# A Perceiver block with a top-4 expert layer: where the residual rows are kept, and what the lists' padding rows do

## The chip, the cores and the metric

The kernel runs on 1 core of one Trainium2 chip. The metric is the device time of one execution in microseconds, lower is better. Every time below is of the kernel before.

## The reference

16 sequences of 64 rows of 512 numbers (1024 rows in all) go through cross attention, self attention and an expert layer. Each adds to the rows that came in.

```python
x = x + _L0_xattn_ref(_layernorm(x, axis=-1), ctx_2048, mask_BxS2_bk0)
x = x + _L0_attn_ref(_layernorm(x, axis=-1), L0_attn_w_q, L0_attn_w_k, L0_attn_w_v, L0_attn_w_o)
x = x + _L0_ffn_ref(_layernorm(x, axis=-1), L0_ffn_gate_w, L0_ffn_Wg, ...)

# in _L0_ffn_ref: 32 experts, 4 of them for each row
logits = x2d @ gate_w.T
_, sel = jax.lax.top_k(jax.nn.sigmoid(logits), TOP_K)
w = take_along_axis(softmax(logits), sel); w = w / w.sum(axis=-1, keepdims=True)
large = sum over experts e of  w[t, e] * ((silu(x @ Wg[e]) * (x @ Wu[e])) @ Wd[e])
small = the same with the 16 pair weights cWg, cWu, cWd at sel // 2
return large + 0.05 * small
```

In the text "x2" is x after the second line, and "xn" its layernorm, the expert layer's input. The output is x2 plus the experts' rows.

With these inputs the router makes 4096 choices. An expert gets between 42 and 264 rows. The last ones in the order of execution get 121 (expert 28), 142 (29), 105 (30) and 150 (31) rows. One expert, the ninth, has more than 208: 264, so 56 of its rows are left over for an overflow block of 128 list entries.

## The kernel before

**First stage (to about 285 us).** Eight tiles of 128 rows pass through both attentions. For each tile SyncE (`store_rows`) stores x2 into `acc_dram` (the trace's x_scratch) and xn into `xn_dram` (xn_scratch). Per tile, GpSimd's `scatter` writes the row numbers and weights of the choices into `list_dram`, which has one region for each expert. Before that the whole `list_dram` is filled with pads: entries with weight 0 whose row number lies in 1024 to 1279. The pads' numbers are made by an iota on GpSimd and one operation on VectorE (line 1260); SyncE waits for it (`lists_empty`) ahead of the store of the pads.

`acc_dram` has 1024 + 256 rows. The 256 spare rows behind the real ones are where pads are added. GpSimd fills them with zeros by four stores (line 560), counted on the semaphore `added`; from then on every wait on `added` starts at ZEROED = 64.

**Second stage (from about 289 us).** The 32 experts follow one another. An expert always works on 208 list entries: a first block of 128 and a second one of 80 (CAP2), pads included.

- SyncE loads the weights and two copies of the list's part: `idx` for the gather, `back` for the add.
- GpSimd (`gather_rows`) fetches the rows of xn in two indirect DMAs, 128 and 80 entries. Its `bounds_check` of 1023 makes it leave pads out.
- TensorE transposes them (lines 886 and 887), and does gate, up, pair and down products (lines 912, 924, 950). ScalarE and VectorE split operands in a high and a low part, and apply silu and the multiplication.
- ScalarE (line 1132, first block) and VectorE (line 1481, second block) scale the result by the list's weights into `y_sb`, of which there are two. In both engines `y_out(x)` first waits until the adds of expert x - 2 have landed (`added`).
- GpSimd (`add_rows`) adds the 128 and the 80 rows to `acc_dram` by two indirect DMAs with `compute_op=ALU.add` (line 611). They have no bound. It first waits until the adds of the expert before have landed, since rows of two experts can be the same.

GpSimd's order is: gather for the expert three ahead, then the adds of the expert before.

**Overflow.** SyncE's `block_c` loads the list entries and the weights again. Its adds wait for all 64 adds of the experts, and so does VectorE's scaling at line 1517. Ahead of that VectorE copies the transposed rows (`xn1T`, line 1507), behind `y_out` of expert 31 in its queue; TensorE's products of this block (lines 981 and 987) wait for that copy.

**End.** GpSimd waits for the adds and signals `y_complete`. SyncE then copies the first 1024 rows of `acc_dram` into the output and waits for it:

```python
sp.wait_ge(y_complete, 1)
sp.dma_start(of, acc_dram[0:B * S, :]).then_inc(out_stored, DMA)
sp.wait_ge(out_stored, DMA)
```

Of the kernel before, what the change touches and what calls it, by code (L numbers as in the profile page):

```python
# [13 lines left out]
F32 = mybir.dt.float32  # L14
# [5 lines left out]
ALU = mybir.AluOpType  # L20
# [3 lines left out]
P = 128  # L24
# [24 lines left out]
def perceiver_moe(nc, x, ctx_in, mask, w_q, w_k, w_v, w_o, gate_w, Wg, Wu, Wd, cWg, cWu, cWd, out):  # L49
# [13 lines left out]
    REGION = CAP + OVB * P  # L63
    LISTW = -(-E * REGION // P)
    KMAX = most_blocks(E, B * S, TOPK * B * S)
    SPARE = 256
    STEP = P // 2
    ZEROED = SPARE // STEP * DMA
    CAP2 = CAP - P
    XS_SCALE = float(D) ** -0.5  # L70
    SS_SCALE = float(HD) ** -0.5
    assert BT == 2 and T % 2 == 0 and H * S == 1024 and E * REGION == LISTW * P and CI == P and F2 == 64
    assert B * S % SPARE == 0 and CAP <= SPARE and ZEROED > 2 * DMA

    mask = mask.bitcast(U8)
    xf = x.rearrange("b s d -> (b s) d")
# [2 lines left out]


    xn_dram = nc.dram_tensor("xn_scratch", (B * S, D), F32, kind="Internal").ap()
    acc_dram = nc.dram_tensor("x2_scratch", (B * S + SPARE, D), F32, kind="Internal").ap()
    mark_dram = nc.dram_tensor("mark_scratch", (DMA, 1), F32, kind="Internal").ap()
    list_dram = nc.dram_tensor("list_scratch", (E * REGION, 2), I32, kind="Internal").ap()

    with ExitStack() as stack:
# [182 lines left out]
        sv = {n: sem(n) for n in sc_names}  # L269

        y_complete = sem("y_complete")
        out_stored = sem("out_stored")
        empty = sb("empty", [P, LISTW, 2], I32)


# [99 lines left out]
        def _(sp):  # L375
# [34 lines left out]

            def store_rows(x):
                sp.wait_ge(sig["x2_done"], x.t + 1 + CREDIT)
                sp.dma_start(acc_dram[bass.ds(x.t * P, P), :], x2[:, x.par, :]).then_inc(x2_stored[x.par], DMA)
                if not (isinstance(x.t, int) and x.t + 2 >= T):
                    load_x(x.ahead(2))
                sp.wait_ge(sig["ln3_done"], x.t + 1 + CREDIT)
                sp.dma_start(xn_dram[bass.ds(x.t * P, P), :], xn3[:, x.par, :]).then_inc(xn_stored[x.par], DMA)
# [95 lines left out]
            overflow(sp, block_c)  # L513

            sp.wait_ge(y_complete, 1)
            sp.dma_start(of, acc_dram[0:B * S, :]).then_inc(out_stored, DMA)
            sp.wait_ge(out_stored, DMA)

        @block.gpsimd
        def _(pool):  # L520
# [12 lines left out]
                                    pattern=[[-1, P]], channel_multiplier=1).then_inc(ident_ready, 1)  # L533
            nc.gpsimd.memset(zrow[:, :], 0.0).then_inc(pool_chain, 1)
            nc.gpsimd.memset(empty[:, :, 1], 0).then_inc(pool_chain, 1)
            nc.gpsimd.iota(empty[:, :, 0], [[1, LISTW]], base=0, channel_multiplier=LISTW).then_inc(pool_chain, 1)
            nc.gpsimd.memset(tri[:, :], 0.0).then_inc(pool_chain, 1)
            nc.gpsimd.memset(ones[:, :], 1.0).then_inc(pool_chain, 1)
            nc.gpsimd.iota(iota_e[:, :], [[1, E]], base=0, channel_multiplier=0,
# [15 lines left out]
                                    pattern=[[-1, P]], channel_multiplier=1).then_inc(pool_chain, 1)  # L555
            pool.wait_ge(pool_chain, 15)
            pool.sem_inc(const_ready, 1)
            power("ln1", 0, 0)
            for n in range(B * S, B * S + SPARE, STEP):
                nc.gpsimd.dma_start(acc_dram[n:n + STEP, :], zrow[0:STEP, :]).then_inc(added, DMA)  # L560
            nc.gpsimd.dma_start(mark_dram, zrow[0:DMA, 0:1]).then_inc(scattered, DMA)

            power("ln2", 1, 0)
            pool.wait_ge(list_zeroed, DMA)
# [27 lines left out]

            for q in xn_stored + x2_stored:
                pool.wait_ge(q, CREDIT * DMA + T // 2 * DMA)
            pool.wait_ge(added, ZEROED)

            def gather(dst, at):
                return nc.gpsimd.indirect_dma_start(dst, None, xn_dram, bass.IndirectOffsetOnAxis(ap=at, axis=0),  # L598
# [9 lines left out]

            def add(src, at):

                return nc.gpsimd.indirect_dma_start(acc_dram, bass.IndirectOffsetOnAxis(ap=at, axis=0), src, None,  # L611
                                                    compute_op=ALU.add)

            def add_rows(x):
                pool.wait_ge(back_loaded[x.ring], (x.round + 1) * DMA)
                pool.wait_ge(sg["y0_done"], x.e + 1 + CREDIT)
                pool.wait_ge(sg["y1_done"], x.e + 1 + CREDIT)
                pool.wait_ge(added, x.e * (2 * DMA) + ZEROED)
                settle(pool)
                add(y_sb[x.par][:, 0, :], back[x.ring][:, 0, 0:1]).then_inc(added, DMA)  # L620
                add(y_sb[x.par][0:CAP2, 1, :], back[x.ring][0:CAP2, 1, 0:1]).then_inc(added, DMA)
# [19 lines left out]

            def add_c(k):
                pool.wait_ge(sv["c_y_done"], k + 1)
                pool.wait_ge(added, k * DMA + ZEROED + E * 2 * DMA)
                settle(pool)
                add(y_sb[0][:, 0, :], idx_c[:, 0:1]).then_inc(added, DMA)
                pool.wait_ge(added, k * DMA + ZEROED + (E * 2 + 1) * DMA)
                pool.sem_inc(sv["c_added"], 1)

            def first_of_c(x):  # L650
# [14 lines left out]
            with pool.If(count > 1):  # L665
                with pool.Fori(1, count) as k:
                    gather_c(k)
                    add_c(k)
            pool.wait_ge(added, ZEROED + E * 2 * DMA)
            pool.sem_inc(y_complete, 1)  # L670

        @block.tensor
# [320 lines left out]
        def _(act):  # L993
# [133 lines left out]

            def y_out(x):
                act.wait_ge(sg["y0_full"], x.e + 1 + CREDIT)
                act.wait_ge(added, x.e * (2 * DMA) + (ZEROED - 2 * DMA))  # L1130
                act.wait_ge(back_loaded[x.ring], (x.round + 1) * DMA)
                nc.scalar.mul(y_sb[x.par][:, 0, :], y_bank[0][:, :], back[x.ring][:, 0, 1:2].bitcast(F32)).then_inc(
                    sg["y0_done"], 1)
# [30 lines left out]
        def _(dve):  # L1164
# [91 lines left out]
            residual1(zero)  # L1256
            dve.wait_ge(const_ready, 1)
            link(v.tensor_copy(run[:, :], base_e[:, :]))

            link(v.tensor_scalar(empty[:, :, 0], empty[:, :, 0], SPARE - 1, B * S, ALU.bitwise_and, ALU.bitwise_or))  # L1260
            dve.sem_inc(lists_empty, 1)
            cp_w("wo", 1, 3)

            def residual2(z):
# [211 lines left out]

            def y_out(x):
                dve.wait_ge(sg["y1_full"], x.e + 1 + CREDIT)
                dve.wait_ge(added, x.e * (2 * DMA) + (ZEROED - 2 * DMA))
                dve.wait_ge(back_loaded[x.ring], (x.round + 1) * DMA)  # L1480
                v.tensor_scalar(y_sb[x.par][:, 1, :], y_bank[1][:, :], back[x.ring][:, 1, 1:2].bitcast(F32), None,
                                ALU.mult).then_inc(sg["y1_done"], 1)
# [22 lines left out]
            def block_c(k):  # L1505
                dve.wait_ge(sv["c_xT_full"], k + 1)
                v.tensor_copy(xn1T[:, :, :], chunks(tp[0], P)).then_inc(sv["c_xT_done"], 1)
                dve.wait_ge(sv["c_silu_done"], k + 1)
                v.tensor_tensor(act_a[:, 0, 0:P], act_g[:, 0, 0:P], g_bank[1][:, 0:P], ALU.mult)
                v.tensor_tensor(act_a[F2:P, 1, 0:P], act_g[F2:P, 1, 0:P], g_bank[0][F2:P, P:2 * P], ALU.mult)  # L1510
                v.scalar_tensor_tensor(out=act_a[:, 2, 0:P], in0=act_g[:, 2, 0:P], scalar=SMALL_SCALE,
                                       in1=g_bank[2][:, P:2 * P], op0=ALU.mult, op1=ALU.mult).then_inc(
                                           sv["c_mul_done"], 1)
                dve.wait_ge(sv["c_y_full"], k + 1)
                dve.wait_ge(sv["c_idx_loaded"], (k + 1) * DMA)
                dve.wait_ge(added, k * DMA + ZEROED + E * 2 * DMA)
                v.tensor_scalar(y_sb[0][:, 0, :], y_bank[0][:, :], idx_c[:, 1:2].bitcast(F32), None,
                                ALU.mult).then_inc(sv["c_y_done"], 1)

# [26 lines left out]
```

## Time and profile before

| | us |
|---|---|
| median of 3 runs | 662.38 (661.44 to 662.5) |
| profiled execution, its own time | 663.67 |
| profiled execution, span from first to last instruction | 661.3 |
| TensorE busy | 571.1 (86%) |
| VectorE busy | 423.0 (64%) |
| GpSimd busy | 257.2 (39%) |

The span is 2.37 us shorter than the profiled execution's own time. The mean granted clock of TensorE is 0.953 of full speed (2.4 GHz); 0.50 in a row is 1.2 GHz.

### The profile page before, as it was taken

What the parts mean: (1) busy time and instruction counts of PE and PEld (TensorE: products, weight loads), DVE (VectorE), ACT (ScalarE), POOL (GpSimd) and SP (SyncE); (2) the same over time, 40 slices, a digit from 0 to 9 for tenths busy, and PEclk for the clock granted to TensorE, in tenths of its full rate; (3) what the DMA queues carried; (4) which work ended last, traced back from release to release, by engine and by line L of the source; (5) the groups of instructions that cost most, each with busy time, mean ns of one, the idle gap of its engine ahead of it and who ended that gap; (6) DMA issues with size and microseconds to landing.
All of it is one profiled execution on the core that took longest, in us unless ns stands there. A gap on an engine that the chain in (4) does not pass through costs nothing.

```text
span 661.3 us, 13930 instructions
## 1 busy us (share of the span) xinstructions
PE 571.1 (86%) x4734; PEld 488.4 (74%) x4735; DVE 423.0 (64%) x841; ACT 282.7 (43%) x464; POOL 257.2 (39%) x211
## 2 busy tenths in 40 slices
PE   4899898989898897309999999999999999899960
PEld 3587584848575765108999999999999998899850
DVE  2655848575766647485887667767878777686510
ACT  1431222323131311205676556756667666566310
POOL 5001030311203030262466656565676564754430
PEclk9999999989998999758999999999999999999985
DMA  8603030304121000537799999889999899977754
GB/s 304 232 1 114 3 116 1 114 0 113 32 81 35 13 33 1 155 86 221 202 234 228 241 265 217 215 187 253 254 234 226 214 228 268 265 195 180 161 75 146
DMA packets 95067, 101.57 MB, mean 154 GB/s; under 512 B 27853, under 2 KB 61645, under 8 KB 95008
## 3 DMA queue, kind: packets, MB, share of 16 engines
q1 hardware_dynamic: 81280, 78.36, 40.0%
q0 software_dynamic: 13760, 22.86, 19.0%
q8 instruction: 16, 0.26, 0.2%
q14 instruction: 11, 0.09, 0.0%
HBM read 87.75 MB, written 21.02 MB: 164 GB/s over the span
## 4 chain that ended last, share of the span: by engine, by line
PE 48%; issue 24%; DVE 9%; DMA 6%; POOL 6%; ACT 4%; SPq 1%; POOLq 0%; ACTq 0%; DVEq 0%
PE bank L950 11%; PE bank L912 10%; PE bank L924 5%; PE pair L924 5%; PE pair L912 5%; POOL list_scratch L573 3%; PE tpair L686 3%; PE bank L713 2%; PE bank L744 2%; DMA ctx_sb<-xn_scratch,idx 2%; PE tpair L886 2%; DMA x_scratch<-ctx_sb,back 1%; POOL x_scratch L611 1%; ACT gu_hi L1087 1%; DVE cgu_lo L1431 1%
## 5 line engine op out<-in xcount | busy, mean ns | idle before, releaser
L611 POOL DMA_INDIRECT x_scratch<-ctx_sb,back x64 | 127.3, 1989 | 115.4 <-DMA x_scratch<-ctx_sb,back 63.2
L523 POOL TENSOR_TENSOR rstd<-vare,neghalf 128x1 f32<-128x1 f32 x24 | 13.6, 566 | 190.5 <-DVE vare L1184 190.2
L598 POOL DMA_INDIRECT ctx_sb<-xn_scratch,idx x64 | 73.6, 1150 | 34.0 <-issue 25.8
L912 PE MATMUL bank<-xT_hi,gu_hi 128*128 128x208 f32 x256 | 72.9, 285 | 2.6 <-DVE probs_buf L1447 2.6
L912 PE MATMUL bank<-xT_hi,gu_lo 128*128 128x208 f32 x256 | 70.6, 276 | 0.0
L912 PE MATMUL bank<-xT_lo,gu_hi 128*128 128x208 f32 x256 | 70.5, 276 | 0.0
L886 PE MATMUL tpair<-ident,ctx_sb 128*128 128x128 f32 x128 | 33.2, 321 | 22.4 <-DMA ctx_sb<-xn_scratch,idx 22.4
L912 PEld LDWEIGHTS bank<-xT_hi,gu_hi 128*128 128x128 f32 x256 | 49.9, 195 | 3.3 <-DVE probs_buf L1447 2.6
L912 PEld LDWEIGHTS bank<-xT_lo,gu_hi 128*128 128x128 f32 x256 | 49.6, 194 | 0.0
L912 PEld LDWEIGHTS bank<-xT_hi,gu_lo 128*128 128x128 f32 x256 | 49.6, 194 | 0.0
L573 POOL DMA_INDIRECT list_scratch<-entry,slot x32 | 31.7, 992 | 40.6 <-DVE slot L1318 30.9
L886 PEld LDWEIGHTS tpair<-ident,ctx_sb 128*128 128x128 f32 x128 | 26.7, 209 | 24.4 <-issue 16.9
L1431 DVE TENSOR_TENSOR dn_lo<-wvT,dn_hi 128x1024 fp32r<-128x1024 f32 x32 | 39.1, 1222 | 4.7 <-ACT cdn_hi L1117 4.4
L1431 DVE TENSOR_TENSOR gu_lo<-wqT,gu_hi 128x1536 fp32r<-128x1536 f32 x16 | 28.1, 1759 | 19.6 <-ACT cgu_hi L1090 19.4
L950 PE MATMUL bank<-dn_hi,aT_hi 128*128 128x512 f32 x98 | 39.1, 399 | 1.1 <-DVE aT_lo L1431 1.1
L1431 DVE TENSOR_TENSOR xT_lo<-tpair,xT_hi 128x832 fp32r<-128x832 f32 x32 | 32.6, 1019 | 11.0 <-ACT xT_hi L1083 11.0
L950 PE MATMUL bank<-dn_lo,aT_hi 128*128 128x512 f32 x98 | 38.4, 391 | 0.0
L1083 ACT CAST xT_hi<-tpair 128x832 fp32r<-128x832 f32 x32 | 27.2, 851 | 22.2 <-PE tpair L887 21.9
L1456 DVE SCALAR_TENSOR_TENSOR probs_buf<-probs_buf,bank 128x416 f32<-128x416 f32 x16 | 9.4, 587 | 42.4 <-ACT probs_buf L1107 42.4
L1107 ACT ACTIVATE probs_buf<-pair 128x416 f32<-128x416 f32 x16 | 8.3, 517 | 63.2 <-PE bank L924 63.2
L912 PE MATMUL pair<-xT_hi,gu_hi 128*128 128x208 f32 x128 | 35.1, 274 | 0.0
L912 PE MATMUL pair<-xT_hi,gu_lo 128*128 128x208 f32 x128 | 35.1, 274 | 0.0
(228 smaller groups left out, 1581.1 us busy)
## 6 DMA issues: line engine op xcount, KB each, us to landing
wvT<-in_L_ffn_Wd_dram SPq DMA_DIRECT2D x33, 256.0 KB, 5.3
wvT<-in_L_ffn_Wd_dram SPq DMA_DIRECT2D x66, 128.0 KB, 6.1
ctx_sb<-in_ctx_dram SPq DMA_DIRECT2D x8, 1024.0 KB, 5.3
wqT<-in_L_ffn_Wg_dram SPq DMA_DIRECT2D x17, 384.0 KB, 3.5
wqT<-in_L_ffn_Wu_dram SPq DMA_DIRECT2D x17, 384.0 KB, 4.4
wkT<-in_L_ffn_Wg_dram SPq DMA_DIRECT2D x16, 384.0 KB
wkT<-in_L_ffn_Wu_dram SPq DMA_DIRECT2D x16, 384.0 KB
woT<-in_L_ffn_cWg_dram SPq DMA_DIRECT2D x17, 256.0 KB, 5.3
```

The source lines that it names most:

```text
L523: nc.gpsimd.tensor_tensor(rstd[:, col:col + 1], vare[:, col:col + 1], neghalf[:, :], ALU.pow).then_inc(sig[f"{n}_rstd"], 1)
L573: nc.gpsimd.indirect_dma_start(list_dram, bass.IndirectOffsetOnAxis(ap=slot[:, x.par, k:k + 1], axis=0), entry[:, x.par, k, :], None).then ...
L598: return nc.gpsimd.indirect_dma_start(dst, None, xn_dram, bass.IndirectOffsetOnAxis(ap=at, axis=0), bounds_check=B * S - 1, oob_is_err=False)
L611: return nc.gpsimd.indirect_dma_start(acc_dram, bass.IndirectOffsetOnAxis(ap=at, axis=0), src, None, compute_op=ALU.add)
L686: last = nc.tensor.transpose(dst, src, ident[0:size, 0:size])
L713: last = nc.tensor.matmul(dst, lhsT[:, c, :], rhs[:, c, :], start=(c == 0), stop=(c == NC - 1))
L886: nc.tensor.transpose(rows_ps[:, c, 0:P], xg[x.par][:, 0, c::NC], ident[:, :])
L912: last = nc.tensor.matmul(dst, lhsT(pw, c), xT[px][:, c, x.par, :], start=(c == 0 and n == 0), stop=(c == NC - 1 and n == 2))
L924: last = nc.tensor.matmul(pair_bank[s], cw[pw][:, s, c, :], xT[px][:, c, :, :].rearrange("p a n -> p (a n)"), start=(c == 0 and n == 0), s ...
L950: last = nc.tensor.matmul(y_bank[blk][:, :], lhsT, rhs, start=(n == 0), stop=(n == len(terms) - 1))
L1083: copy(xT[0][:, :, x.par, :], rows_ps[:, :, 0:CAP]).then_inc(sg["xhi_done"], 1)
L1431: return v.tensor_tensor(dst_of(parts[1]), src, plain(dst_of(parts[0])), ALU.subtract)
```

## The change

x2 rows are stored straight into the output tensor, and the experts' rows are added there. The scratch tensor with its spare rows is gone, and so are the zero stores into them and the copy into the output at the end. All pads get the row number 1024 straight from the iota, and the add has the bound that the gather has, so that pads are left out; the operation on VectorE is gone. The count on `added` starts at 64 as before, now by four stores of 16 numbers of 4 bytes each.

```diff
-    SPARE = 256
-    STEP = P // 2
-    ZEROED = SPARE // STEP * DMA
+    ADDED = 4 * DMA
...
-    acc_dram = nc.dram_tensor("x2_scratch", (B * S + SPARE, D), F32, kind="Internal").ap()
-    mark_dram = nc.dram_tensor("mark_scratch", (DMA, 1), F32, kind="Internal").ap()
+    mark_dram = nc.dram_tensor("mark_scratch", (5, DMA), F32, kind="Internal").ap()
...
-                sp.dma_start(acc_dram[bass.ds(x.t * P, P), :], x2[:, x.par, :]).then_inc(x2_stored[x.par], DMA)
+                sp.dma_start(of[bass.ds(x.t * P, P), :], x2[:, x.par, :]).then_inc(x2_stored[x.par], DMA)
...
             sp.wait_ge(y_complete, 1)
-            sp.dma_start(of, acc_dram[0:B * S, :]).then_inc(out_stored, DMA)
-            sp.wait_ge(out_stored, DMA)
...
-            nc.gpsimd.iota(empty[:, :, 0], [[1, LISTW]], base=0, channel_multiplier=LISTW).then_inc(pool_chain, 1)
+            nc.gpsimd.iota(empty[:, :, 0], [[0, LISTW]], base=B * S, channel_multiplier=0).then_inc(pool_chain, 1)
...
             pool.sem_inc(const_ready, 1)
+            pool.sem_inc(lists_empty, 1)
             power("ln1", 0, 0)
-            for n in range(B * S, B * S + SPARE, STEP):
-                nc.gpsimd.dma_start(acc_dram[n:n + STEP, :], zrow[0:STEP, :]).then_inc(added, DMA)
-            nc.gpsimd.dma_start(mark_dram, zrow[0:DMA, 0:1]).then_inc(scattered, DMA)
+            nc.gpsimd.dma_start(mark_dram[0], zrow[0:DMA, 0:1]).then_inc(scattered, DMA)
+            for n in range(ADDED // DMA):
+                nc.gpsimd.dma_start(mark_dram[1 + n], zrow[0:DMA, 0:1]).then_inc(added, DMA)
...
-                return nc.gpsimd.indirect_dma_start(acc_dram, bass.IndirectOffsetOnAxis(ap=at, axis=0), src, None,
-                                                    compute_op=ALU.add)
+                return nc.gpsimd.indirect_dma_start(of, bass.IndirectOffsetOnAxis(ap=at, axis=0), src, None,
+                                                    bounds_check=B * S - 1, oob_is_err=False, compute_op=ALU.add)
...
-            link(v.tensor_scalar(empty[:, :, 0], empty[:, :, 0], SPARE - 1, B * S, ALU.bitwise_and, ALU.bitwise_or))
-            dve.sem_inc(lists_empty, 1)
```

In all waits on `added` ZEROED is replaced by ADDED, with the same value.

SyncE's queue at the very end of the program, before: the last weight loads of the overflow block, its loop's end, then the copy.

```order
L446 DMA wvT<-in_L_ffn_Wd_dram 128x512
L448 DMA wvT<-in_L_ffn_Wd_dram 64x512 x2
L455 DMA woT<-in_L_ffn_cWd_dram 128x512
L354 REGISTER_ALU
L354 COMPARE_AND_BRANCH
L353 UNCONDITIONAL_BRANCH
L516 DMA out_dram<-x_scratch 32x16384
L86 UNCONDITIONAL_BRANCH
```

The same place after the change, where nothing stands between the loop's end and the last branch.

```order
L441 DMA wvT<-in_L_ffn_Wd_dram 128x512
L443 DMA wvT<-in_L_ffn_Wd_dram 64x512 x2
L450 DMA woT<-in_L_ffn_cWd_dram 128x512
L349 REGISTER_ALU
L349 COMPARE_AND_BRANCH
L348 UNCONDITIONAL_BRANCH
L82 UNCONDITIONAL_BRANCH
```

Only the copy's DMA is gone from SyncE; nothing else moved. VectorE's queue near the start, before, where it ends the first tile's second layernorm and makes the pads' numbers:

```order
L1188 TENSOR_SCALAR xn<-x_in,mv,rstd 128x512
L1258 COPY run<-base_e 128x32
L1260 TENSOR_SCALAR empty<-empty 128x276
L1196 COPY woT<-tpair 128x512 x2
L1196 COPY ctxT_buf<-tpair 128x512
```

After the change the queue goes on without the operation on `empty`:

```order
L1181 TENSOR_SCALAR xn<-x_in,mv,rstd 128x512
L1251 COPY run<-base_e 128x32
L1189 COPY woT<-tpair 128x512 x2
L1189 COPY ctxT_buf<-tpair 128x512
L1174 BN_STATS stat<-x_in 128x6
```

One instruction left this queue; the rest keeps its order.

## Rows read from the trace of the kernel before

**Rows 1.** SyncE's own waits: what waited for what, us in total, times, longest.

```profile
SPq L86 <- DMA out_dram<-x_scratch: 7.6, 1, 7.6
SPq L408 <- DVEq L1261: 7.4, 1, 7.4
```

**Rows 2.** SyncE in order of time, the end: start us, us, engine, line, what.

```profile
652.73 0.61 SPq L516 DMA_DIRECT2D out_dram<-x_scratch  x1
```

**Rows 3.** TensorE by windows: window, us, busy by engine, clock, DMA share, GB/s.

```profile
300.00:600.00 300.00, 295.55 (x1995) 279.06 (x1994) 216.64 (x289) 193.26 (x292) 175.92 (x112) 1.00 0.92 231
```

**Rows 4.** Chain of waits, 628 us to the end: start us, us, what.

```profile
631.79 0.76 DVE ctx_sb L1481
...
634.47 4.32 DMA x_scratch<-ctx_sb,back
...
641.56 4.19 DMA x_scratch<-ctx_sb,back
...
645.77 0.76 DVE ctx_sb L1517
...
647.35 1.56 POOL x_scratch L611
```

**Rows 5.** GpSimd in order of time, adds of experts 29, 30 and 31.

```profile
624.57 1.77 POOL L611 DMA_INDIRECT x_scratch<-ctx_sb,back  x1 [0.30 <-issue]
...
632.61 1.56 POOL L611 DMA_INDIRECT x_scratch<-ctx_sb,back  x1 [6.27 <-DVE ctx_sb L1481]
634.47 1.43 POOL L611 DMA_INDIRECT x_scratch<-ctx_sb,back  x1 [0.30 <-issue]
639.70 1.56 POOL L611 DMA_INDIRECT x_scratch<-ctx_sb,back  x1 [3.80 <-DMA x_scratch<-ctx_sb,back]
641.56 1.43 POOL L611 DMA_INDIRECT x_scratch<-ctx_sb,back  x1 [0.30 <-issue]
```

**Rows 6.** Windows of single transfers: columns as in rows 3.

```profile
634.50:638.50 4.00, 4.00 (x26) 4.00 (x26) 0.00 (x0) 0.00 (x0) 1.40 (x1) 0.66 0.85 111
649.40:651.80 2.40, 0.00 (x0) 0.00 (x0) 0.00 (x0) 0.00 (x0) 0.00 (x0) 0.50 0.86 109
291.40:292.50 1.10, 0.00 (x0) 0.00 (x0) 0.88 (x4) 0.00 (x0) 0.80 (x2) 0.50 0.55 145
```

**Rows 7.** TensorE in order of time around the overflow block.

```profile
629.66 0.64 PE L972 MATMUL tpair<-ident,ctx_sb 128*128 128x128 f32 x4
633.84 3.63 PE L981 MATMUL bank<-xn1T,wqT 128*128 128x128 f32 x16 [3.54 <-DVE xn1T L1507]
...
638.20 1.95 PE L981 MATMUL pair<-xn1T,woT 128*128 128x128 f32 x16
642.29 1.98 PE L987 MATMUL bank<-wvT,probs_buf 128*128 128x512 f32 x4 [2.14 <-DVE probs_buf L1511]
644.11 1.02 PE L987 MATMUL bank<-woT,probs_buf 128*128 128x512 f32 x2
```

**Rows 8.** Granted clock, windows of 0.1 us: columns as in rows 3.

```profile
633.80:633.90 0.10, 0.06 (x1) 0.07 (x1) 0.00 (x0) 0.00 (x0) 0.10 (x1) 0.50 0.00 0
...
647.40:647.50 0.10, 0.00 (x0) 0.00 (x0) 0.00 (x0) 0.00 (x0) 0.10 (x1) 0.65 0.00 0
```

**Rows 9.** Page, DMA queues: GpSimd's queue, packets, MB, share.

```profile
q0 software_dynamic: 13760, 22.86, 19.0%
```

**Rows 10.** GpSimd's groups by form: count, busy us, mean ns, idle before.

```profile
L611 POOL DMA_INDIRECT x_scratch<-ctx_sb,back x64 | 127.3, 1989 | 115.4 <-DMA x_scratch<-ctx_sb,back 63.2 <-DVE ctx_sb L1481 28.4 <-issue 23.8
L598 POOL DMA_INDIRECT ctx_sb<-xn_scratch,idx x64 | 73.6, 1150 | 34.0 <-issue 25.8 <-PE tpair L887 8.1
...
L560 POOL DMA_DIRECT2D x_scratch<-zrow x4 | 2.4, 604 | 0.0
```

**Rows 11.** Chain of waits and GpSimd in order of time: expert 0's second gather.

```profile
291.07 2.18 DMA ctx_sb<-xn_scratch,idx
291.07 0.99 POOL L598 DMA_INDIRECT ctx_sb<-xn_scratch,idx  x1 [0.31 <-issue]
```

**Rows 12.** Chain of waits, and TensorE's waits from 300 to 630 us.

```profile
569.20 6.96 DMA ctx_sb<-xn_scratch,idx
PE tpair L886 <- DMA ctx_sb<-xn_scratch,idx: 2.4, 2, 2.0
```

**Rows 13.** VectorE in order of time, near the start.

```profile
27.04 0.30 DVE L1260 TENSOR_SCALAR empty<-empty 128x276 int32<-128x276 int32 x1
28.09 0.69 DVE L1196 COPY woT<-tpair 128x512 f32<-128x512 f32 x1 [0.74 <-PE tpair L686]
```

More of the change, by code:

```diff
@@ L72, in perceiver_moe @@
     assert BT == 2 and T % 2 == 0 and H * S == 1024 and E * REGION == LISTW * P and CI == P and F2 == 64
-    assert B * S % SPARE == 0 and CAP <= SPARE and ZEROED > 2 * DMA
     mask = mask.bitcast(U8)
@@ L271, in perceiver_moe @@
         y_complete = sem("y_complete")
-        out_stored = sem("out_stored")
         empty = sb("empty", [P, LISTW, 2], I32)
@@ L594, in _ @@
                 pool.wait_ge(q, CREDIT * DMA + T // 2 * DMA)
-            pool.wait_ge(added, ZEROED)
             def gather(dst, at):
@@ L617, in add_rows @@
                 pool.wait_ge(sg["y1_done"], x.e + 1 + CREDIT)
-                pool.wait_ge(added, x.e * (2 * DMA) + ZEROED)
+                pool.wait_ge(added, x.e * (2 * DMA) + ADDED)
                 settle(pool)
@@ L643, in add_c @@
                 pool.wait_ge(sv["c_y_done"], k + 1)
-                pool.wait_ge(added, k * DMA + ZEROED + E * 2 * DMA)
+                pool.wait_ge(added, k * DMA + ADDED + E * 2 * DMA)
                 settle(pool)
                 add(y_sb[0][:, 0, :], idx_c[:, 0:1]).then_inc(added, DMA)
-                pool.wait_ge(added, k * DMA + ZEROED + (E * 2 + 1) * DMA)
+                pool.wait_ge(added, k * DMA + ADDED + (E * 2 + 1) * DMA)
                 pool.sem_inc(sv["c_added"], 1)
@@ L668, in _ @@
                     add_c(k)
-            pool.wait_ge(added, ZEROED + E * 2 * DMA)
+            pool.wait_ge(added, ADDED + E * 2 * DMA)
             pool.sem_inc(y_complete, 1)
@@ L1129, in y_out @@
                 act.wait_ge(sg["y0_full"], x.e + 1 + CREDIT)
-                act.wait_ge(added, x.e * (2 * DMA) + (ZEROED - 2 * DMA))
+                act.wait_ge(added, x.e * (2 * DMA) + (ADDED - 2 * DMA))
                 act.wait_ge(back_loaded[x.ring], (x.round + 1) * DMA)
@@ L1478, in y_out @@
                 dve.wait_ge(sg["y1_full"], x.e + 1 + CREDIT)
-                dve.wait_ge(added, x.e * (2 * DMA) + (ZEROED - 2 * DMA))
+                dve.wait_ge(added, x.e * (2 * DMA) + (ADDED - 2 * DMA))
                 dve.wait_ge(back_loaded[x.ring], (x.round + 1) * DMA)
@@ L1515, in block_c @@
                 dve.wait_ge(sv["c_idx_loaded"], (k + 1) * DMA)
-                dve.wait_ge(added, k * DMA + ZEROED + E * 2 * DMA)
+                dve.wait_ge(added, k * DMA + ADDED + E * 2 * DMA)
                 v.tensor_scalar(y_sb[0][:, 0, :], y_bank[0][:, :], idx_c[:, 1:2].bitcast(F32), None,
```

## The prediction

> **What bounds the kernel now.** I read three views. First the busy times in windows: from 300 to 600 us TensorE is busy for 295.55 of 300 us at full clock, with the DMA engines at 0.92 [rows 3]. So the expert stage is TensorE's, and whatever speeds its transfers up can win at most the 4.45 us that TensorE is idle there. Second the chain of waits at the end: behind 631 us it leaves TensorE and goes through VectorE's scaling, the adds of expert 30, those of expert 31, the scaling of the overflow block and its add [rows 4]. Here time is latency of adds that wait for each other. Third SyncE's own waits: the copy into the output is issued at 652.73 us, when all is added [rows 2], takes 0.61 us to issue, and SyncE then waits 7.6 us for it [rows 1]. Nothing else runs meanwhile.
>
> **The change, part by part.**
>
> *The copy.* It starts at 652.73 and its wait ends at 652.73 + 0.61 + 7.6 = 660.94; the span ends at 661.3, 0.36 later. Without it the 0.36 follow at 652.73 directly: **8.2 us** less. Nothing covers them, and nothing is put in their place; SyncE's queue has only the last branch left.
>
> *Pads that are no longer added.* 32 x 208 + 128 = 6784 list entries are added, 4096 of them rows; 2688 are pads. Does a bound really leave a pad out? GpSimd's queue moved 22.86 MB [rows 9]. The adds are 6784 x 2 KB = 13.89 MB, the zero stores 256 x 2 KB = 0.52, the scatters 0.03. That leaves 8.4 MB for the gathers, which is 4096 x 2 KB: their pads moved no bytes. I expect the same of the adds. What a row costs: the 208 rows of expert 30 kept the 16 DMA engines at 0.85 for 4.0 us, so 0.85 x 4.0 x 16 / 208 = 0.26 us of one engine for a row; the overflow block's 128 rows give 0.86 x 2.4 x 16 / 128 = 0.26 too [rows 6]. Pads cost 2688 x 0.26 / 16 = 44 us of all 16 DMA engines over the run, but TensorE hides nearly all of it. Two places are left.
>
> *Inside the expert stage.* TensorE waits for gathered rows for 2.4 us, once for 2.0, at about 575 us; that gather was issued at 569.20 and took 6.96 us [rows 12], among two experts' weights and the adds ahead of it. An expert has 82 pads on average (2616 / 32), so 82 x 0.26 / 16 = 1.3 us of DMA work is gone ahead of this gather. I take **1.3 us**; the bounds are 0 (the weights were in its way, not the adds) and 2.4 (the whole wait).
>
> *The tail.* Expert 29 has 66 pads, and its adds land last among the overflow block's weight loads: issued until 626.34 [rows 5], released at about 631.7, when VectorE goes on at 631.79 [rows 4]. 66 x 0.26 / 16 = 1.1 us less, so 630.7. That moves VectorE's scaling, its copy of xn1T behind it, and TensorE's products from 633.84 to 632.75 [rows 7]. Now the clock. TensorE's last work ahead of them ended at 629.66 + 0.64 = 630.30, and at 633.80 the clock stood at 1.2 GHz, 3.5 us later [rows 8]; the first 16 products took 3.63 us, where the last 16, back at 2.4 GHz, took 1.95 [rows 7]. With the gap down to 2.45 us I expect the clock to stay up, as it did over the gap from 640.15 to 642.29, behind which four products of 512 columns took 1.98 us, the pace of the two that follow [rows 7]. The 40 products then take 40 x 1.95 / 16 = 4.9 us instead of 6.3 (633.84 to 640.15), so 1.4 us less. TensorE's last result, ready at 645.13, comes 1.1 + 1.4 = 2.5 us earlier, at 642.6.
>
> The adds must keep up with that. The first add of expert 30 began at 632.61 and now begins at 631.5; both are issued in 1.56 + 0.30 + 1.43 = 3.3 us, so until 634.8. The second one is all pads (105 rows). Expert 0's second gather was too (80 rows): it began at 291.07, was issued in 0.99, and landed 2.18 after its begin, 1.2 after its issue [rows 11]. So expert 30 is done at 636.0, instead of 634.47 + 4.32 = 638.8. Expert 31 begins 0.9 later, as 639.70 did after 638.8, at 636.9; it is issued at 640.2. Its 150 rows are 128 and 22; at the pace of before it landed 2.76 us behind its issue (641.56 + 4.19 = 645.75, issue ended 642.99), with all pads it would be 1.2: I take 2.0, so 642.2. The scaling of the overflow block waits for both, 642.6 and 642.2: it starts near 642.75 instead of 645.77 [rows 4]. **3.0 us**. Below: 0, if nothing of this helps; above: the adds' whole gain with no TensorE behind it, 645.77 - 642.2 = 3.6.
>
> *The overflow block's add.* 56 rows instead of 128. Issued by 648.91, it moved data from 649.4 to 651.8 [rows 6]. Spread evenly over the engines, 72 rows less would be 72 x 0.26 / 16 = 1.2 us. Against that: expert 0's first gather, 80 rows of 128 entries, ran for 1.1 us at a share of only 0.55 [rows 6]; at 0.55 x 1.1 x 16 / 80 = 0.12 us for a row an even spread would have taken 5 x 0.12 = 0.6. So the rows that are left are not spread evenly, and an engine may still have its full eight. I take **0**; bounds 0 and 1.2.
>
> The Trainium skill (DMA: Bandwidth & Descriptors, The descriptor swizzle) says that in a transfer to 128 partitions each engine serves eight fixed ones, four neighbours and the four 32 further. The first 56 entries would then leave six engines with eight rows each, and this add as long as before; that is the value I took. By an even spread the sum would be 1.2 us better.
>
> *Issue cost of the bound.* A gather has the bound and takes 1150 ns on GpSimd, an add without it 1989 [rows 10]. Nothing there says that a bound costs; I take 0. Bounds: 0.5 us less for an add (1.56 in quiet down to the quiet gather's 0.99), and, as no row has an add with a bound, no gain or some tenths more.
>
> *The start.* Four zero stores of 604 ns [rows 10] become four short ones: they lie in GpSimd's idle time. VectorE's 0.30 us at line 1260 lies ahead of a wait of 0.74 for TensorE [rows 13]: 0. SyncE no longer waits 7.4 us for it [rows 1], so that the pads' store and the next context load start up to 7.4 us earlier; neither is waited for there: 0. If that cover failed, the 276 KB of pads would be in the way of the wo loads for about 1 us.
>
> **Sum.** 8.2 + 1.3 + 3.0 + 0 = 12.5. The profiled span goes from 661.3 to 648.8, its own time from 663.67 to 651.2. The runs' median is 662.38, 1.29 below the profiled execution: 662.38 - 12.5 = **649.9 us**.
>
> **The rivals.**
>
> *The clock falls all the same.* With a gap of 2.45 us it isn't certain: it also fell at 647.4, only 2.3 us after TensorE's last product [rows 7, 8]. Then only the shift of 1.1 us is left of TensorE's 2.5: its result comes at 644.0, the scaling at 644.2, 1.6 earlier instead of 3.0. 8.2 + 1.3 + 1.6 = 11.1: 651.3 us.
>
> *The pads cost as before.* The change would not do what it says there: an accumulating transfer with a bound might still do each entry's work, or other waits (weights behind which the adds queue) set the tail. The gathers' bytes speak against it. Then 8.2 alone: 654.2 us.
>
> *More is won.* The whole 2.4 in the stage, an even spread in the last add (1.2), shorter issues. 8.2 + 2.4 + 3.0 + 1.2 = 14.8: 647.6 us, down to about 647.
>
> *The bound makes each add's issue long.* This is the way to the other side. Let an add take g more on GpSimd. Five issues lie on the tail's path (experts 30 and 31, overflow): 5g. In the stage GpSimd idles about 3.5 us per expert ahead of the adds (115.4 / 32 [rows 10]), so up to g = 1.75 is hidden there, and beyond it 32 x (2g - 3.5) is lost. From g of about 1.85 on, 5 x 1.85 + 32 x 0.2 = 15.7 outweighs 12.5 and the kernel is slower; at g = 2 it is 10 + 16 - 12.5 = 13.5 over, 676 us. The gather's 1150 ns speaks against.
>
> The skill's same page (Anatomy of one DMA) gives about 2.0 us as fixed cost of any such DMA, mostly the write receipt. By it an add of pads alone would land 0.8 us later than the 1.2 of the row, and the tail would win about 2.2 instead of 3.0: 650.7 us, inside the range.
>
> **How the numbers follow.** Forecast 0.42; clock falls 0.20; pads cost as before 0.15; more is won 0.13; long issues 0.03; the rest (small waits that move) 0.07. The likeliest is 649.9 us. The range of 8 in 10 reaches over the fall of the clock to the copy alone, and down to most of "more is won": 647.3 to 654.4. A measurement of this kernel can tell about 0.2% from no change, 1.3 us; every case but one wins more. Faster 0.95, same 0.02, slower 0.03.
>
> **What the changed profile would show.** No DMA of SyncE behind the overflow block's weights, and the span's end within 0.5 us of the last release. GpSimd's queue at about 22.86 - 5.5 - 0.5 = 16.8 MB. Expert 30's add landing about 1.2 us behind its second issue. TensorE's 16 products after the overflow transposes in 2 us (clock up) or 3.6 (clock down). The overflow add as long as before or 1 us shorter. TensorE's wait for gathered rows in the stage down from 2.4. Wrong would be: the queue's MB unchanged, adds of over 3 us on GpSimd, or a stage in which TensorE idles more than 4.45 us because the transfers' new times collide with the weight loads.

## The result, and the profile after

| | before | after |
|---|---|---|
| median of 20 runs each, us | 661.16 (658.85 to 666.25) | 657.85 (654.43 to 661.25) |
| profiled execution, own time | 663.67 | 655.48 |
| its span | 661.3 | 653.6 |
| mean granted clock of TensorE | 0.953 | 0.959 |

The ratio of the two on record is 0.993, with a 95% interval of [0.991, 0.995]: the changed kernel is faster by 4.6 us, between 3.3 and 6.0 (the medians of the table by themselves are 3.3 apart). I had said 649.9 us, 12.5 less than before. Sign right, size wrong, and 657.85 lies above my range. The two profiled executions are 8.2 us apart because that of before was at the slow end of its kernel's runs and that of after at the fast end of its own. Single runs of one kernel scatter by some 3 us, so below the profiles are used for where a wait is, and the medians for what an edit is worth.

First the head of the page after the change. TensorE's busy time is what it was, the bytes of GpSimd's queue (q0) fell from 22.86 MB [rows 9] to 16.85.

```profile
span 653.6 us, 13994 instructions
...
PE 571.4 (87%) x4734; PEld 489.1 (75%) x4735; DVE 422.0 (65%) x840; ACT 282.5 (43%) x464; POOL 254.3 (39%) x211
...
DMA packets 94955, 93.47 MB, mean 143 GB/s; under 512 B 30589, under 2 KB 64381, under 8 KB 94928
q0 software_dynamic: 13696, 16.85, 13.4%
```

SyncE's own waits after (sum, count, mean of one). The wait of 7.6 us for the copy [rows 1] is gone, and a new one of 2.2 us stands at line 82, the end of the engines' block. The view puts it down to TensorE, which had been done for long; the wait is for all engines, and the one that really came last is GpSimd, as the next view shows.

```profile
SPq L82 <- POOLq L663: 27.9, 1, 27.9
SPq L82 <- PEq L82: 2.2, 1, 2.2
```

What GpSimd does in that time shows in the instructions of line 82 (shortest/median/longest in ns, then first and last begin). Its DRAIN, the last thing it does, takes 2.19 us behind the landing of the last add, and the last instruction of the program comes at 653.6.

```profile
L82 POOLq DRAIN  x1: 2192/2192/2192, 651.2 to 651.2; - x1
L82 SPq EVENT_SEMAPHORE  x1: 17/17/17, 653.6 to 653.6; - x1
```

Before, the same DRAIN was there, begun at 652.8, and lay under the copy:

```profile
L86 POOLq DRAIN  x1: 2196/2196/2196, 652.8 to 652.8; - x1
```

The chain of waits after, in order of time (begin, length, engine, tile, line). The first row is the largest surprise: a weight load of the very start, 14.13 us from issue to landing. From 630.84 on stands the tail that answers to [rows 4].

```profile
6.90 14.13 DMA xn<-in_L_attn_w_k_dram
...
630.84 0.59 DVE ctx_sb L1471
...
632.89 3.17 PE bank L974 x16
636.06 3.20 PE pair L974 x24
...
641.39 2.86 PE bank L980 x6
...
644.47 0.76 DVE ctx_sb L1507
...
646.12 1.55 POOL out_dram L604
```

And the adds of the tail on GpSimd (begin, issue time, tile, and in brackets the idle time ahead), of experts 30, 31 and the overflow block; they answer to [rows 5].

```profile
631.73 1.55 POOL L604 DMA_INDIRECT out_dram<-ctx_sb,back  x1 [5.59 <-DVE ctx_sb L1471]
633.59 1.42 POOL L604 DMA_INDIRECT out_dram<-ctx_sb,back  x1 [0.30 <-issue]
...
638.03 1.55 POOL L604 DMA_INDIRECT out_dram<-ctx_sb,back  x1 [3.02 <-issue]
639.95 1.42 POOL L604 DMA_INDIRECT out_dram<-ctx_sb,back  x1 [0.37 <-issue]
...
646.12 1.55 POOL L604 DMA_INDIRECT out_dram<-ctx_sb,idx_c  x1 [4.75 <-DVE ctx_sb L1507]
```

So three things had to be told apart: what the start lost and to what; what the copy was really worth; and what the pads were worth.

### The profile page after: what moved, and what is told of

It is laid out like the page before. It is cut to its first block, busy times and chain, and to the rows that moved or that the text cites. A ratio compares the mean times of both kernels' runs of the same rounds, so it can differ in the third digit from the quotient of the medians.

```text
span 653.6 us, 13994 instructions
## 1 busy us (share of the span) xinstructions
PE 571.4 (87%) x4734; PEld 489.1 (75%) x4735; DVE 422.0 (65%) x840; ACT 282.5 (43%) x464; POOL 254.3 (39%) x211
## 2 busy tenths in 40 slices
DMA packets 94955, 93.47 MB, mean 143 GB/s; under 512 B 30589, under 2 KB 64381, under 8 KB 94928
## 3 DMA queue, kind: packets, MB, share of 16 engines
q0 software_dynamic: 13696, 16.85, 13.4%
## 4 chain that ended last, share of the span: by engine, by line
PE 50%; issue 26%; DVE 8%; POOL 5%; DMA 5%; ACT 3%; SPq 1%; ACTq 0%; POOLq 0%; DVEq 0%
PE bank L943 12%; PE bank L905 11%; PE bank L917 5%; PE pair L917 5%; PE pair L905 5%; POOL list_scratch L567 3%; DMA xn<-in_L_attn_w_k_dram 2%; PE tpair L879 2%; PE tpair L679 2%; PE bank L706 2%; PE bank L737 2%; POOL rstd L516 1%; PE tpair L880 1%; DVE cgu_lo L1421 1%; ACT gu_hi L1080 1%
## 5 line engine op out<-in xcount | busy, mean ns | idle before, releaser
L604 POOL DMA_INDIRECT out_dram<-ctx_sb,back x64 | 127.7, 1995 | 113.5 <-DMA out_dram<-ctx_sb,back 52.2
L591 POOL DMA_INDIRECT ctx_sb<-xn_scratch,idx x64 | 71.0, 1110 | 34.0 <-issue 25.0
```

Source lines behind the costliest of these rows:

```text
L604: return nc.gpsimd.indirect_dma_start(of, bass.IndirectOffsetOnAxis(ap=at, axis=0), src, None, bounds_check=B * S - 1, oob_is_err=False, c ...
```

## The experiments

Kernels are compared with the kernel before on the same chip; the ratio is in brackets with its 95% interval.

### Both kernels again, and the start of each

Both kernels run as they are.

> The kernel before, unchanged, for a second trace. In the trace of the changed kernel the fourth part of the wk weights landed at 21.0 us instead of before 18.6, and TensorE was 3.8 us behind at 25 us. Theory A (chance: the first loads sometimes stall, in either kernel): this trace may show a start as late as that or not, the two traces of before may differ by some us there. Theory B (the change's four tiny stores of 16 x 4 bytes at 7 to 10 us disturb the loads): this trace has its first second-layernorm power on GpSimd at 25.8 us again, within 0.3. Span 656 to 664 us.

> The changed kernel, unchanged, for a second trace and its spread. Theory B: the wk load is late again, the first second-layernorm power at 29 us or more, and the ratio is near 0.993. Theory A: that power is back at 25.8, while other executions are late. In both the end shows 2.2 us of a drain on GpSimd behind the last signal, which the copy had covered.

Before again: one run, span 660.4. After again: 656.6 against 661.63 us, 0.9927 [0.9901, 0.9952], span 658.1. Windows of 12 to 20 us (length; busy and count of PE, PEld, DVE, ACT, POOL; granted clock, DMA share, GB/s), first of before, then of before again:

```profile
12.00:20.00 8.00, 6.25 (x46) 4.42 (x45) 3.92 (x10) 2.22 (x6) 0.00 (x0) 1.00 1.05 379
```

```profile
12.00:20.00 8.00, 6.24 (x46) 4.40 (x46) 4.13 (x10) 2.16 (x5) 0.00 (x0) 1.00 1.05 384
```

Then of after, and of after again:

```profile
12.00:20.00 8.00, 4.90 (x38) 3.51 (x36) 3.19 (x8) 2.16 (x5) 0.00 (x0) 1.00 1.12 128
```

```profile
12.00:20.00 8.00, 5.52 (x41) 3.89 (x40) 3.18 (x8) 2.75 (x6) 0.00 (x0) 1.00 1.11 135
```

The DMA engines count as busy all the time in all four, but after the change they move a third of the bytes. What the stretch costs I read at one instruction on GpSimd, the power (x to the -0.5) in the first layernorm of the second tile; "the power" below is always this one. It began at 32.34 and 32.01 in the two traces of before, and at 36.18 and 37.93 in the two of after: 3.8 to 5.9 us are lost up to there. In the DMA groups the two loads of wk into xn land 7.8 us after their issue in before and 11.1 in after (medians), and among TensorE's waits of the first 60 us after the change stands one that before does not have:

```profile
PE tpair L679 <- DMA xn<-in_L_attn_w_k_dram: 3.1, 1, 3.1
```

This is GpSimd's queue in those first microseconds. One store of this kind was there before too (at 9.38 us); the four of line 555 are new:

```profile
7.05 0.77 POOL L553 DMA_DIRECT2D mark_scratch<-zrow  x1
7.81 1.94 POOL L555 DMA_DIRECT2D mark_scratch<-zrow  x4
```

### The changed kernel with the scratch tensor and the copy put back

```diff
-                sp.dma_start(of[bass.ds(x.t * P, P), :], x2[:, x.par, :]).then_inc(x2_stored[x.par], DMA)
+                sp.dma_start(acc_dram[bass.ds(x.t * P, P), :], x2[:, x.par, :]).then_inc(x2_stored[x.par], DMA)
...
             sp.wait_ge(y_complete, 1)
+            sp.dma_start(of, acc_dram[:, :]).then_inc(out_stored, DMA)
+            sp.wait_ge(out_stored, DMA)
```

The adds go to `acc_dram` too.

> The changed kernel with the scratch tensor and the copy into the output put back; pads are still left out by the bound. Theory of the parts: the copy costs its 8.2 us less the 2.2 us drain it covers, so this is 6.0 us slower than the changed kernel, about 2 us slower than before if theory B holds (the late start of 3 to 4 us, less 1.2 in the tail and little in the stage), and 1 to 2 us faster than before if theory A holds. Rival (the copy is worth its full 8.2 us): 8 us slower than the changed kernel.

Measured: 665.09 us, 1.0047 [1.0018, 1.0075]. So what is left of the change when the copy stays is a loss of 3.1 us [1.2, 5.0], though the pads are left out. Its span ends 14.1 us after the last add's begin; before that is 13.95 and 14.09, after 7.48 and 7.39. By the traces the end of the kernel is therefore worth 6.6 to 6.7 us. By the runs, it is 1.0047 against 0.9927 for the kernel without the copy: 8.0 us, give or take 2.6, which holds 6.7 and my 8.2 alike. A second pair below differs in the copy alone, the pads alone (0.9965) against the wide stores (0.983): 8.9 us, give or take 2.8, where the ends of the two traces differ by 6.4. So the size of 6.6 rests on the traces; the runs lean to a larger one and don't settle it.

### The same DRAIN, begun earlier

GpSimd no longer waits for the last add to land; SyncE does, ahead of its own end.

```diff
                 add(y_sb[0][:, 0, :], idx_c[:, 0:1]).then_inc(added, DMA)
-                pool.wait_ge(added, k * DMA + ADDED + (E * 2 + 1) * DMA)
-                pool.sem_inc(sv["c_added"], 1)
+                if not isinstance(k, int):
+                    pool.wait_ge(added, k * DMA + ADDED + (E * 2 + 1) * DMA)
+                    pool.sem_inc(sv["c_added"], 1)
...
-            pool.wait_ge(added, ADDED + E * 2 * DMA)
             pool.sem_inc(y_complete, 1)
...
                 sp.wait_ge(y_complete, 1)
+                sp.wait_ge(added, ADDED + (E * 2 + 1) * DMA)
```

> The changed kernel, but GpSimd doesn't wait for its last add to land; SyncE does, so that GpSimd's 2.2 us drain at the block's end can lie beside the last add's landing (4.7 us from its begin to the signal, 3.1 behind its issue). Theory that the drain is fixed work: 2.2 us faster than the changed kernel, ratio to before 0.990. Rival (the drain waits until GpSimd's DMAs have landed, so it only starts to count then): no gain, 0 us.

Measured: 655.69 us, 0.9915 [0.9888, 0.9943], beside 656.6 for the changed kernel on that chip. The medians' 0.9 us can't be told from nothing. The trace is clearer. GpSimd's DRAIN here:

```profile
L82 POOLq DRAIN  x1: 5117/5117/5117, 648.6 to 648.6; - x1
```

It begins with the last add (648.56) and lasts 5.1 us, as long as that add took from its begin to its release in the changed kernel (646.12 to 651.2). The span ends 5.3 us after the add's begin, instead of 7.4. So the 2.2 us lie under the last transfer, and the DRAIN ends about when that transfer lands. In the three traces with this edit the span ends 5.34, 5.37 and 5.52 us behind the last add's begin, 1.8 to 2.1 us less than in the same kernel without it. The runs can't show this gain: the pairs differ by 0.1%, 0.6% and -0.1%, within their intervals.

### Four stores of 128 KB in place of the four of 64 bytes

```diff
-                nc.gpsimd.dma_start(mark_dram[1 + n], zrow[0:DMA, 0:1]).then_inc(added, DMA)
+                nc.gpsimd.dma_start(wide_dram[n * 64:(n + 1) * 64, :], zrow[0:64, :]).then_inc(added, DMA)
```

These are the zero stores of before, into a scratch tensor that nobody reads.

> The changed kernel, but the four stores that count on the semaphore of the adds are 64 rows of 2 KB into a scratch of their own, as before the change, not 16 numbers of 4 bytes. The four traces with the tiny stores have the second tile's first power on GpSimd at 34.9 to 38.0 us, the two traces of before at 32.0 and 32.3. Theory B1 (the tiny stores stall the loads): it is back at 32.0 to 32.4, and the kernel is about 4.5 us faster than the changed one, ratio to before 0.986. Theory B2 (something else of the change is at fault, such as the pads' list store that leaves SyncE earlier): still 35 or later, ratio 0.993.

Measured: 653.09 against 663.3 us, 0.983 [0.9793, 0.9866], against 0.993 for the changed kernel: 6.6 us faster, give or take 2.8. Stores that move 2000 times the bytes make the kernel faster. In 12 to 20 us the throughput is back:

```profile
12.00:20.00 8.00, 6.89 (x37) 4.36 (x36) 1.90 (x7) 2.19 (x5) 0.00 (x0) 1.00 1.05 367
```

The power is not: it began at 34.59, neither at the 32.0 to 32.4 that I had expected nor at 35 or later. TensorE no longer waits for a load of wk here; what is long in this trace is the first 16 score products, 3.68 us instead of 1.95, which comes and goes with no edit (last section). In a second trace with the same stores (`wide_drain`) they take 1.95 and the power begins at 32.08.

### The short stores later

All five stores of `mark_dram` go behind the first tile's second layernorm, where fewer loads run.

```diff
             power("ln1", 0, 0)
-            nc.gpsimd.dma_start(mark_dram[0], zrow[0:DMA, 0:1]).then_inc(scattered, DMA)
-            for n in range(ADDED // DMA):
-                nc.gpsimd.dma_start(mark_dram[1 + n], zrow[0:DMA, 0:1]).then_inc(added, DMA)
...
             pool.wait_ge(list_zeroed, DMA)
+            nc.gpsimd.dma_start(mark_dram[0], zrow[0:DMA, 0:1]).then_inc(scattered, DMA)
+            for n in range(ADDED // DMA):
+                nc.gpsimd.dma_start(mark_dram[1 + n], zrow[0:DMA, 0:1]).then_inc(added, DMA)
```

> The changed kernel, with all five tiny stores moved behind the wait for the pads' store, near 30 us, when few loads are in flight. B1: start as before (32.0 to 32.4 for the second tile's first power), or even a little earlier as nothing is stored at 7 us; ratio to before 0.986. If the 512 KB of stores were what held the loads together and their absence does the harm, it is still 35 or later.

> late_marks and early_drain together, as a candidate for the best. B1 and the fixed drain: 4.5 + 2.2 less than the changed kernel: near 650 us, ratio to before 0.983. If the stall at the start is not the tiny stores': 655.5 us, ratio 0.991.

The second of these has the earlier DRAIN too. Measured: 654.81 us, 0.9868 [0.9826, 0.991], and 651.58 us, 0.9813 [0.9775, 0.9852]. The window of the first:

```profile
12.00:20.00 8.00, 6.33 (x47) 4.48 (x45) 3.86 (x10) 2.31 (x6) 0.00 (x0) 1.00 1.02 340
```

The power begins at 32.35, as before the change. Moving five 64-byte stores by some 20 us is worth about 4 us (0.9868 against 0.993, give or take 3). In the trace with the earlier DRAIN the power begins at 34.16, with long score products again.

### The short stores in the kernel before

```diff
             nc.gpsimd.dma_start(mark_dram, zrow[0:DMA, 0:1]).then_inc(scattered, DMA)
+            for n in range(4):
+                nc.gpsimd.dma_start(tiny_dram[n], zrow[0:DMA, 0:1]).then_inc(tiny, DMA)
...
             pool.wait_ge(added, ZEROED)
+            pool.wait_ge(tiny, 4 * DMA)
```

> The kernel before, with nothing changed but four more stores of 16 numbers of 4 bytes on GpSimd behind its own one, as the changed kernel has them, onto a semaphore of their own. If the tiny stores alone stall the loads: 12 to 20 us move 130 to 150 GB/s instead of 380, the second tile's first power on GpSimd is at 35 to 38 us instead of 32, and the kernel is 3 to 5 us slower than before, ratio 1.006. If it takes the rest of the change too: start and time as before, ratio 1.000.

Measured: 669.12 against 661.48 us, 1.0123 [1.0085, 1.0162]: 8.1 us slower, give or take 2.6, more than the 3 to 5 expected; 5.7 to 6.0 of it show at the power. Four stores of 64 bytes, added to a kernel that is otherwise untouched, do the harm by themselves. The load that comes late is another one here: TensorE waits 4.7 us for wo (probs_buf) and none for wk. GpSimd's power, first of before, then of this kernel, where the idle time ahead of it, in brackets, doubles:

```profile
32.34 0.68 POOL L523 TENSOR_TENSOR rstd<-vare,neghalf 128x1 f32<-128x1 f32 x1 [6.01 <-DVE vare L1184]
```

```profile
38.00 0.68 POOL L525 TENSOR_TENSOR rstd<-vare,neghalf 128x1 f32<-128x1 f32 x1 [12.02 <-DVE vare L1189]
```

### As many short writes, 2 KB apart

```diff
-                nc.gpsimd.dma_start(mark_dram[1 + n], zrow[0:DMA, 0:1]).then_inc(added, DMA)
+                nc.gpsimd.dma_start(space_dram[n * DMA:(n + 1) * DMA, 0:1], zrow[0:DMA, 0:1],
+                                     allow_slow_non_contiguous=True).then_inc(added, DMA)
```

Still four stores of 16 numbers of 4 bytes at the same place in the program, but each number goes into a row of its own.

> The changed kernel, with the 64 numbers of the four tiny stores 2 KB apart in memory instead of packed in 64 bytes for each store. Theory S (writes into the same few bytes wait for each other and hold the engines up): 12 to 20 us move over 320 GB/s. Theory T (each small write is slow wherever it goes): 150 GB/s or less.

One run: 654.37 us, span 652.0, with 94955 DMA packets, 30589 of them under 512 bytes, both as in the changed kernel. The window and the power are those of the kernel before:

```profile
12.00:20.00 8.00, 5.99 (x45) 4.22 (x45) 4.32 (x13) 2.53 (x6) 0.00 (x0) 1.00 1.06 354
```

```profile
31.46 0.55 POOL L517 TENSOR_TENSOR rstd<-vare,neghalf 128x1 f32<-128x1 f32 x1 [6.01 <-DVE vare L1179]
```

So neither the size of the writes, nor their number, nor the time of their issue does the harm by itself, but that 64 of them go into 256 bytes side by side. This rests on one execution. It moves the numbers of one store apart and the four stores from each other at once, so it doesn't say which of the two matters; the one packed store that every one of these kernels has, before and `spaced_marks_2` included, does no harm that shows. (In the kernel before with the short stores added the window showed 226 GB/s.) Why packed writes do this no trace here shows.

### The pads alone, and the best of all

`pads_only` has the wide stores, and the scratch tensor with its copy; against the kernel before it differs in the bound and the pads' row numbers, in the operation on VectorE that these made needless, and in where the zero stores go. `wide_drain` is the changed kernel with the wide stores and the earlier DRAIN.

> The changed kernel with wide stores in place of the tiny ones, and with scratch tensor and copy put back: against before it differs in the pads alone (left out by the bound, lists filled without VectorE). In the traces so far the stage lost 0 to 3 us and the stretch from the scaling of expert 30 to the last add's begin 1.4 us (21.2 for 22.7). Theory that the pads are worth what the prediction's tail and stage say in part: 2 to 3 us faster than before, ratio 0.996. Rival (they are worth nothing off the tail's 1.2): ratio 0.998 to 1.000.

> Wide stores and the early drain together. late_drain gave 0.9813 with its stores moved; wide_marks gave 0.983. Where both are cures of the same stall, this is again 0.980 to 0.982; GpSimd's drain begins behind the last issue, lasts about 5.1 us, and the span ends 5.3 us behind the last add's begin instead of 7.4.

Measured: 659.75 us, 0.9965 [0.9944, 0.9985], and 651.55 us, 0.9837 [0.9815, 0.9859], against 661.48. The pads are worth 2.3 us [1.0, 3.7]. In `pads_only` the power began at 34.23, with the long score products, in `wide_drain` at 32.08, without them. The second beats both kernels, as does the one with late stores and the earlier DRAIN (0.9813); with the changed kernel at 0.993 they win about 1% more than it does.

## Why the prediction was wrong, step by step

**The start: forecast 0, found +4.6 us.** This is the step that failed. "Four zero stores of 604 ns become four short ones: they lie in GpSimd's idle time" costed the issuing engine alone. GpSimd issues them in 1.94 us, and that indeed is free. What I did not ask is what they do to the transfers beside them, and at 8 to 20 us these are the loads for which TensorE waits. In four traces with the packed stores at this place the power begins at 36.18, 37.93, 38.00 and 34.91, mean 36.8; in the two of before at 32.2. That the stores do it is shown by adding them alone, by moving them, by widening them and by spacing them. How much they cost is less sure. In traces whose first score products take 1.95 us the power begins at 31.5 to 32.4 without the packed stores and at 36.2 to 38.0 with them; where those products take 3.7, at 34.2 to 34.6 without and at 34.91 with them, so that there little is lost beside them. The runs give 4, 6.6 and 8.1 us for the three edits, each give or take about 3.

**The copy: forecast 8.2, found 6.6 in the traces.** "Nothing covers them, and nothing is put in their place" was wrong. The end of GpSimd's block, 2.2 us, had been under the copy and came out when that went; the copy's 8.57 us from its issue to the span's end became 2.4. The last add is 0.3 us quicker from its begin to its release. My own sign for it was that the span would end within 0.5 us of the last release; it ends 2.4 behind it.

**The tail: forecast 3.0, found about 1.5.** From expert 30's scaling in ScalarE to the last add's begin the traces of before show 22.49 and 22.84 us, the first four with the change 21.46, 20.82, 21.51 and 20.96 (the later ones 20.5 to 22.8). Expert 29's release came nearly as worked out, 0.95 us earlier against 1.1 forecast (0.75 against expert 30's scaling, itself 0.2 earlier), and the products began at 632.89 instead of 633.84. Two things failed behind it: the clock, which fell in most traces, and the adds, which were costed too short and are last where the clock stays up.

First the clock. In the profile of after the rival "the clock falls all the same" took place (columns as above):

```profile
632.80:633.50 0.70, 0.61 (x5) 0.61 (x6) 0.00 (x0) 0.00 (x0) 0.48 (x1) 1.00 0.00 0
633.50:637.00 3.50, 3.50 (x19) 3.50 (x19) 0.00 (x0) 0.00 (x0) 1.42 (x1) 0.51 0.54 62
637.00:639.00 2.00, 2.00 (x20) 2.00 (x19) 0.00 (x0) 0.00 (x0) 0.97 (x1) 1.00 0.06 12
```

TensorE had been idle for 2.8 us; its clock was still up when the products began, and fell under them for 3.5 us. Before, with a gap of 3.5, it was down from the first product on [rows 7, 8]. A gap that ends with the clock up has not saved it. The scaling of the overflow block began at 644.47, behind TensorE, 1.3 earlier than 645.77; the rival had said 1.6. In ten traces without the pads the clock fell in eight, even behind a gap of 1.88 us, and stayed up in two, behind 2.63 and 2.49 us. One of the two is `after_again`, TensorE's first 16 products there, and VectorE's scaling of the overflow block:

```profile
637.99 2.05 PE L974 MATMUL bank<-xn1T,wqT 128*128 128x128 f32 x16 [2.63 <-DVE xn1T L1497]
649.06 0.75 DVE L1507 TENSOR_SCALAR ctx_sb<-bank,idx_c 128x512 f32<-128x512 f32 x1 [4.25 <-DMA out_dram<-ctx_sb,back]
```

There the forecast's own case took place. TensorE's last result was ready at 647.70, and VectorE began only at 649.06, when expert 31's adds had landed. The tail was 20.82 us, in the other such trace (`pads_only`) 20.67: 1.9 us won with the clock up, not 3.0.

The missing 1.1 us are the adds'. I let expert 30 be done when its second add, all pads, had landed, 1.2 us behind its issue, at 636.0. The first add was left out: it carries the 105 rows. In after it was issued by 633.28, and the overflow block's add before took 3.8 us from the end of its issue to its release (648.91 to 652.73). That gives 637.1 for the landing and 638.0 for expert 31's first add, which began at 638.03. The prediction's own rows held this number. Expert 31's adds were last in `after_again` because they too took longer: VectorE went on 2.87 us behind their issue, where I had taken 2.0 for the landing. What an add of nothing but pads takes is hidden under it, so whether the about 2.0 us that the Trainium skill (DMA: Bandwidth & Descriptors, Anatomy of one DMA) gives as the fixed cost of a DMA holds for it, no run here shows.

**The overflow block's add: forecast 0, found 0 in its transfer.** Here is the window in which it moved data: 2.5 us at a share of 0.39, against 2.4 at 0.86 for all 128 rows [rows 6].

```profile
648.00:650.50 2.50, 0.00 (x0) 0.00 (x0) 0.00 (x0) 0.00 (x0) 0.00 (x0) 0.50 0.39 46
```

Fewer than half of the rows take as long: the share has halved, not the length, so those left lie on few engines. This is what the Trainium skill (DMA: Bandwidth & Descriptors, The descriptor swizzle) gives for the first 56 of 128 partitions, and the trace agrees.

**The stage: forecast 1.3, found between 0 and 3.** From expert 0's scaling to expert 30's the traces of before show 305.35 and 302.31 us, those with the change 302.22 to 303.85: the two of before differ by more than the effect. What can be read is the reason, and it did not hold. TensorE still waits for a gather, once, for 3.8 us in after, where the two traces of before show 2.4 and 4.0:

```profile
PE tpair L879 <- DMA ctx_sb<-xn_scratch,idx: 3.8, 1, 3.8
```

The pads were not what kept it, though the DMA share in 300 to 600 us fell from 0.92 [rows 3] to 0.85. TensorE's idle time there went from 4.45 to 3.89 us:

```profile
300.00:600.00 300.00, 296.11 (x1999) 280.43 (x2000) 216.54 (x291) 193.26 (x292) 175.12 (x114) 0.99 0.85 220
```

**The bound's issue cost: forecast 0, found 0.** The group of the 64 expert adds, mean 1995 ns against 1989 [rows 10]:

```profile
L604 POOL DMA_INDIRECT out_dram<-ctx_sb,back x64 | 127.7, 1995 | 113.5 <-DMA out_dram<-ctx_sb,back 52.2 <-issue 49.6 <-DVE ctx_sb L1471 11.7
```

The queue's 16.85 MB are the 16.8 forecast: pads move no bytes.

**The sum.** By the traces, start +4.6, end -6.6, tail -1.5, stage -0.9 (the mean of the four traces, 303.0, against that of the two, 303.8; uncertain by more than itself) give -4.4, and the runs say -4.6 [-6.0, -3.3]. So of the 7.9 us between 12.5 forecast and 4.6 measured, 4.6 went to the short stores, 1.6 to the end with its DRAIN, 1.1 to the adds of the tail, 0.4 to the clock's fall (one of those four traces kept it) and 0.4 to the stage, 8.1 in all. The runs close as well with other sizes: about 8.4 for the copy, 6.3 for the stores, 2.3 for the pads. The causes and their signs are shown, the split between stores and copy is known to some 2 us. Of the rivals, the fall of the clock came true in most traces; pads that cost as before, an even spread of the overflow's rows and a long issue did not. No case of mine let the start lose. With its 4.6 the forecast would have been 654.5, and with the end and the tail as found 657.6.

## What to carry to other kernels

Cost a small store by what runs beside it, not by its issue: before a DMA goes into a stretch where TensorE waits for loads, ask where its bytes land, and keep many small writes out of the same few bytes (spread them, or make them late). When the last transfer of a kernel is removed, list what was hidden under it, the ends of the other engines' blocks among them, and start those before the new last transfer has landed. Where a wait is for several transfers, work out the landing of each, not only of the one issued last. And a clock that is up when work begins behind a gap may still fall during that work, so don't count on a shorter gap: here it was survived in two traces of ten.

## What the runs showed of the hardware

- Four stores that write 64 numbers of 4 bytes into 256 adjacent bytes held a core's DMA throughput at 128 to 146 GB/s in the window of 12 to 20 us (226 when added to the kernel before), where it was 379 without them, 354 with the same numbers 2 KB apart and 367 with 2 KB to a row. The DMA share read 1.05 to 1.18 in all of these: busy engines are no sign of moved bytes.
- GpSimd's DRAIN takes 2.19 us when all its transfers have landed, and 5.1 to 5.3 us when it begins with the last add, to about the time at which that add lands.
- TensorE's clock fell under the 40 products of the overflow block in eight of ten traces without the pads, behind gaps of 1.88 to 2.93 us, and stayed up in two, behind 2.49 and 2.63.
- Pads left out by the bound cost no bytes, but leave one small packet each: from before to `pads_only`, which differ in the pads and in no count of other packets, those under 512 bytes went from 27853 to 30541, 2688 more, and there are 2688 pads. All packets together stayed 95067.
- Left open: in four of thirteen traces (earlier DRAIN, wide stores, late stores with earlier DRAIN, pads alone) the first 16 score products took 3.65 to 3.68 us in place of 1.95, with the granted clock shown as full, and the power is about 2 us later (34.2 to 34.6 against 31.5 to 32.4, without the packed stores). It goes with no edit. The row of before and that of the wide stores:

```profile
13.86 1.95 PE L727 MATMUL bank<-ctxT_buf,xn1T 128*64 128x256 f32 x16 [0.88 <-ACT xn1T L1004]
```

```profile
14.34 3.68 PE L721 MATMUL bank<-ctxT_buf,xn1T 128*64 128x256 f32 x16 [0.88 <-ACT xn1T L998]
```
